# Two-layer transformer kernel, table added by TensorE: loads by step, later output products, bias of the values in bf16

## The chip, the cores and the metric

One core of a Trainium2 chip runs the whole program. The metric is the device time of one execution in microseconds (us). A time is the median of several runs; the profile is of one execution, with its own time.

## The reference, cut to what matters

A stream `x` of 16 sequences of 256 tokens, 128 wide, goes through two layers. Each adds an attention of 16 heads (8 wide each) and a routed feed-forward net, both from the same normalised input.

```
xn = layernorm(x)
# layer 0: causal attention, clipped scores; one expert of 8 per token, 512 slots each
s  = clip(q @ k.T * 8**-0.5, -10, 10) + causal mask;  a0 = softmax(s) @ v @ Wout.T
x  = x + a0 + gate * (W[e] @ xn + b[e])
xn = layernorm(x)
# layer 1: 38 offsets between query and key, a table pos_bias[offset, head], biased q, k, v, a gate
s  = q @ k[n - offset] * 8**-0.5 + pos_bias;  a1 = (softmax(s) @ v * sigmoid(gate)) @ Wout.T + bout
x  = x + a1 + (two of 8 experts, gelu, 512 hidden) + (shared expert)
```

## The kernel before, in words

Every engine has its program, written out by hand; the order of the work on an engine is the order in the code, and semaphores tie the engines together. The attention of a layer runs over 8 steps of two sequences (blocks) each: `body(s)` in layer 0, `body1(s)` in layer 1, with `n = 2 * s` the first block of the step. A step works on its two blocks and prepares the queries, keys and values of the next step.

**Queries and keys.** `turn(s+1)` (L1356) transposes the normalised tokens on TensorE, `project(s+1)` (L1362, L1363) makes q in the PSUM tile `psA` and k in `psB`. Both are split in three bf16 parts: ScalarE takes the high part (L1161 to L1168), VectorE the middle (`split`, L678 to L683), GpSimd the low one (`low`, L533). SyncE writes the parts to a scratch in DRAM (`spread`, L311: four DMAs a step, each after the low parts), waits until they have landed, and reads them back as 48 rows on each half of the partitions (`load(n)`, L335: for each block 12 DMAs of 24, 16 or 8 rows of 4 KB). The rows of `GROUPS` say which part stands in which row of q and of k, so that one bf16 matmul over 48 rows sums six products of parts. There are three buffers of a block for q and for k (`QKB`). Behind the first load, SyncE also brings tables and weights to the chip and fills slots (L353, L371, L287); the lines of the position table (L276) are written to DRAM ahead of all that, as the seventh and eighth DMA.

**Scores.** A block has five units of scores (1024 columns of a PSUM pair each). In layer 0 `score(n, i)` (L1408) fills `psS[0]` and `psS[1]` in turn, ScalarE takes the exponential (L1194), VectorE clips it (`clip`, L694), and `weigh(n, 0..2)` (L1445, fp32) sums values and denominators in `psN`. In layer 1 each block first has `rank(m, i)` (L1612, and the table by L1619), whose row maxima VectorE takes in `maxima` (L905) and `negate`; `turn_maxima` (L1635) transposes them, ScalarE copies them out (`maxima_out`, L1272) and SyncE puts them as three more rows behind q (`load_maxima`, L348). Then `score1(n, i)` (L1408, the table by L1582) is final and ScalarE takes its exponential (L1282). `ranked` units share `psS[0]`: `rank` of a unit waits for `maxima` of the unit before. TensorE adds the table in all units (`ADDED = ()`).

**Behind the scores.** `finish(u, n)` on VectorE waits for `weigh(n, 2)`, takes the reciprocal (L704, L706) and makes `heads` (L710); `out_project(u, n)` (L1454) on TensorE waits for that; `add_out(n)` (L716) adds the product to the stream. In layer 1 `stream` (L876) adds the expert's output of layer 0, `moments_of` and `normalise` prepare the tokens of the next step but one. `values1` makes v in `psB` and `psA`, its bias with a matmul of one row in fp32:

```python
pe.matmul(ps[rows, 0:T], one_row[:], bias_v[:, h2].rearrange("a b d -> a (b d)"), start=True, stop=False,
          skip_group_check=True)
```

**Between the stages.** After layer 0's last routing step `slots0()` on VectorE gives the slots of the tokens, and GpSimd scatters them with 32 indirect DMAs (`scatter0`, L563); the expert products of layer 0 and the first block of layer 1 follow. `slots1()` and 64 indirect DMAs (L610) do the same after layer 1's attention; then come the experts of layer 1 and the sum.

Of the kernel before, what the change touches and what calls it, by code (L numbers as in the profile page):

```python
# [19 lines left out]
P = 128  # L20
# [11 lines left out]
GROUPS = (((0, 0, 0), (0, 1, 2)), ((1, 1), (0, 1)), ((2,), (0,)))  # L32
# [10 lines left out]
QKB, VB = 3, 4  # L43
# [20 lines left out]
def build(nc, x, wqkv0, wout0, wg0, w_exp0, b_exp0, wqkv1, bqkv1, wout1, bout1, wgate1, bgate1, pos_bias,  # L64
          gate_w, gate_b, w1, b1, w2, b2, ws1, bs1, ws2, bs2, out):

    scr_q = nc.dram_tensor("scr_q", (4, 3, P, T), BF16, kind="Internal").ap()
    scr_k = nc.dram_tensor("scr_k", (4, 3, P, T), BF16, kind="Internal").ap()
# [6 lines left out]
    with ctx:  # L75
# [17 lines left out]
        bias_v = sb("bias_v", [1, 2, NB, BLK])  # L93
        one_row = sb("one_row", [1, BLK])
# [6 lines left out]
        tables = sb("tables", [P, 5 * TW])  # L101
# [52 lines left out]
        smax = sb("smax", [P, PAIRS, NB])  # L154
        mrest = sb("mrest", [P, PAIRS, NB])
        mparts = sb("mparts", [P, 3, PAIRS, NB], BF16)
        mT = sb("mT", [3 * NB * PAIRS, P], BF16)
# [15 lines left out]
        qs = [sb(f"qs{u}", [P, PAIRS, T], BF16) for u in range(QKB)]  # L173
        ks = [sb(f"ks{u}", [P, PAIRS, T], BF16) for u in range(QKB)]
# [21 lines left out]
        qk_in = [sem(f"qk_in{u}") for u in range(QKB)]  # L196
# [14 lines left out]
        combined = sem("combined")  # L211
# [55 lines left out]
        def _(sp):  # L267
# [6 lines left out]
            sp.wait_ge(lines_done, 1)  # L274
            for a in range(2):
                sp.dma_start(bass.AP(tensor=scr_line.tensor, offset=scr_line.offset + a * H * BLK * (LINE + 1),  # L276
                                     ap=[[BLK * (LINE + 1), H], [LINE + 1, BLK], [1, LINE - 1]]),
                             bass.AP(tensor=tables[:].tensor, offset=tables[:].offset + a * LINE,
                                     ap=[[5 * TW, H], [0, BLK], [1, LINE - 1]])).then_inc(lines_in, 16)

# [21 lines left out]
            def spread(step):  # L302

                if step >= 2:
                    for n in (2 * step - 4, 2 * step - 3):
                        sp.wait_ge(qk_in[n % QKB], 192 * (n // QKB + 1))
                at = step - NS * layer[0]
                for n, (scr, w) in enumerate(((scr_q, "q"), (scr_k, "k"))):
                    sp.wait_ge(lo_done, 2 * step + n + 1)
                    for u in range(2):  # L310
                        sp.dma_start(scr[2 * (step % 2) + u].rearrange("i p t -> p i t"),  # L311
                                     parts[w][:, :, u * T:(u + 1) * T]).then_inc(scratch_in, 16)
                if layer[0]:
                    sp.dma_start(scr_x[at], xnT[:]).then_inc(xnT_kept, 16)
                sp.wait_ge(scratch_in, 64 * (step + 1))
# [7 lines left out]
            def load(n):  # L323

                if n >= QKB:
                    sp.wait_ge(scored, UNITS * (n - QKB + 1))
                for j, (scr, to) in enumerate(((scr_q, qs), (scr_k, ks))):
                    row = 0
                    for group in GROUPS:
                        which = group[j]  # L330
                        step_of_parts = P * T * (which[1] - which[0] if len(which) > 1 else 0)
                        rows = DK * len(which)
                        for h2 in range(2):
                            at = BLK * h2 + row
                            sp.dma_start(to[n % QKB][at:at + rows, :, :].rearrange("r a t -> r (a t)"),  # L335
# [84 lines left out]
            def body1(s, first, last):  # L420
                n = 2 * s
                if not last:
                    keep(s + 1)
                    spread(s + 1)
                    load(n + 2)
# [1395 lines left out]
```

## Time and profile before

| what | value |
|---|---|
| time, median of 3 runs | 1243.44 us (1242.85 to 1244.11) |
| profiled execution, its own time | 1240.27 us |
| span of its profile | 1238.5 us |
| TensorE busy | 913.5 us, 74% |
| VectorE busy | 525.1 us, 42% |
| ScalarE busy | 329.1 us, 27% |
| GpSimd busy | 285.5 us, 23% |
| mean granted TensorE clock | 0.884 |

The span is what the profile shows of one execution; 1.8 us lie around it. [...] In a row of a timeline, the bracket at the end is the idle time of the engine ahead of the row and what ended it. SPq is SyncE's queue: the time that issuing a DMA takes there.

### The profile page before, as it was taken

The page shows a single profiled execution, that of the slowest core. Times are in us where ns is not written, and L with a number is a line of the kernel's source. Part 1 is how long each engine was busy: PE and PEld are TensorE (multiplying, and loading weights), DVE is VectorE, ACT ScalarE, POOL GpSimd, SP SyncE. Part 2 cuts the span into 40 slices and gives each one's busy share as a digit, 9 for nine tenths or more (in the row PEclk, how much of TensorE's full clock was granted, in tenths as well). Part 3 has the DMA queues.
Part 4 walks back from the last instruction along what each step waited for, and adds up shares of the span by engine and source line. Part 5 has one row for each costly group of instructions (what it writes and reads, how often), then busy time and mean ns, then how long its engine had stood idle before and what let it go on. Part 6 is the DMA issues. An engine that isn't in the chain of part 4 may idle for free.

```text
span 1238.5 us, 28419 instructions
## 1 busy us (share of the span) xinstructions
PE 913.5 (74%) x11746; PEld 693.6 (56%) x11746; DVE 525.1 (42%) x1139; ACT 329.1 (27%) x555; POOL 285.5 (23%) x276
## 2 busy tenths in 40 slices
PE   3356777777514488989898989898683399999990
PEld 2234555555413366666766666666462288888660
DVE  5154859767603334444444444443631022222342
ACT  1223433444201022222222222222130143434330
POOL 3011406111653201111101010000177200000675
PEclk9977877989757578999999999999897599999995
DMA  6683333333133311121212111111021366666332
GB/s 86 138 201 110 114 99 116 106 112 111 44 121 94 94 44 57 45 62 49 62 35 68 49 60 47 53 46 53 13 64 52 97 186 196 189 191 179 83 109 71
DMA packets 135267, 114.81 MB, mean 93 GB/s; under 512 B 15661, under 2 KB 115706, under 8 KB 135162
## 3 DMA queue, kind: packets, MB, share of 16 engines
q1 hardware_dynamic: 129018, 100.68, 28.9%
q0 software_dynamic: 6144, 12.60, 3.5%
q8 instruction: 83, 1.36, 0.5%
q14 instruction: 22, 0.18, 0.0%
HBM read 68.28 MB, written 40.36 MB: 88 GB/s over the span
## 4 chain that ended last, share of the span: by engine, by line
PE 40%; SPq 14%; POOL 14%; DVE 13%; issue 10%; DMA 8%; ACT 1%; POOLq 0%; DVEq 0%; ACTq 0%
PE psN L1445 7%; POOL x_slots L610 5%; PE psS L1619 5%; SPq L335 5%; POOL tables L631 5%; PE psS L1582 5%; PE psS L1408 4%; DMA tables<-in_L_ffn_w 4%; PE psS L1612 4%; PE psN L1770 3%; POOL x_slots L563 3%; SPq L284 2%; PE psS L1586 2%; DVE rden L704 2%; DVE granules L905 2%
## 5 line engine op out<-in xcount | busy, mean ns | idle before, releaser
L905 DVE TENSOR_REDUCE granules<-psS 128x16 f32<-128x1024 f32 x80 | 97.7, 1222 | 245.3 <-PE psS L1619 209.1
L1282 ACT ACTIVATE wide_all<-psS 128x1024 f32<-128x1024 f32 x80 | 81.9, 1024 | 299.3 <-PE psS L1582 265.0
L1408 PE MATMUL psS<-qs,ks 48*64 48x256 bf16 (+7 forms) x2048 | 108.6, 247 | 47.1 <-DMA ks<-scr_k 43.3
L1445 PE MATMUL psN<-wide_all,vals 128*32 128x192 f32 (+3 forms) x2048 | 134.5, 341 | 4.5 <-DVE wide_all L694 4.5
L694 DVE SCALAR_TENSOR_TENSOR wide_all<-wide_all,cap 128x1024 f32<-128x1024 f32 x80 | 107.4, 1358 | 70.9 <-ACT wide_all L1194 70.8
L1445 PE MATMUL psN<-wide_all,ones_pad 128*32 128x192 f32 (+3 forms) x2048 | 128.3, 334 | 0.0
L1408 PEld LDWEIGHTS psS<-qs,ks 48*64 48x64 bf16 (+1 forms) x2048 | 88.9, 114 | 69.2 <-DMA ks<-scr_k 36.5
L1194 ACT ACTIVATE wide_all<-psS 128x1024 f32<-128x1024 f32 x80 | 80.9, 1024 | 132.6 <-PE psS L1408 132.4
L533 POOL TENSOR_TENSOR q_parts<-q_rest,q_parts 128x512 bf16<-128x512 f32 x16 | 18.6, 1162 | 410.7 <-DVE q_parts L683 410.7
L631 POOL DMA_INDIRECT tables<-y_slots,slots_at x64 | 61.5, 960 | 198.7 <-DMA y_slots<-tables 179.5
L1332 ACT ACTIVATE wide_all<-psS,tables 128x256 f32<-128x256 f32 x160 | 63.0, 475 | 142.9 <-PE psS L1760 95.0
L1582 PE MATMUL psS<-tables,ident 128*128 128x256 bf16 (+2 forms) x1152 | 97.6, 240 | 0.0
L1582 PEld LDWEIGHTS psS<-tables,ident 128*128 128x128 bf16 x1152 | 85.0, 99 | 7.6
L1445 PEld LDWEIGHTS psN<-wide_all,vals 128*32 128x32 f32 x2048 | 61.5, 120 | 46.5 <-issue 22.1
L1445 PEld LDWEIGHTS psN<-wide_all,ones_pad 128*32 128x32 f32 x2048 | 66.9, 123 | 24.4 <-issue 9.5
L610 POOL DMA_INDIRECT x_slots<-XN,slots_at x64 | 62.0, 969 | 77.7 <-DVE slots_at L988 58.5
L1770 PE MATMUL psN<-tables,wide_all 128*128 128x128 f32 x640 | 79.6, 278 | 0.0
L1760 PE MATMUL psS<-tables 128*128 128x256 f32 x320 | 77.5, 387 | 0.0
L1770 PEld LDWEIGHTS psN<-tables,wide_all 128*128 128x128 f32 x640 | 74.5, 192 | 1.5
L1619 PE MATMUL psS<-tables,ident 128*128 128x256 bf16 (+2 forms) x768 | 74.2, 251 | 0.0
L1612 PE MATMUL psS<-ks,qs 48*64 48x128 bf16 (+3 forms) x1024 | 54.4, 245 | 19.4 <-DMA ks<-scr_k 10.5
L1612 PEld LDWEIGHTS psS<-ks,qs 48*64 48x64 bf16 x1024 | 43.9, 112 | 39.1 <-DVE granules L905 15.5
(241 smaller groups left out, 1178.5 us busy)
## 6 DMA issues: line engine op xcount, KB each, us to landing
tables<-in_L_ffn_w SPq DMA_DIRECT2D x80, 256.0 KB, 3.0
scr_q<-q_parts SPq DMA_DIRECT2D x32, 192.0 KB, 2.1
scr_k<-k_parts SPq DMA_DIRECT2D x32, 192.0 KB, 2.2
qs<-scr_q SPq DMA_DIRECT2D x64, 96.0 KB
ks<-scr_k SPq DMA_DIRECT2D x64, 96.0 KB
x_slots<-ones_sq SPq DMA_DIRECT2D x8, 640.0 KB, 3.9
tables<-x_slots SPq DMA_DIRECT2D x40, 128.0 KB, 2.4
y_slots<-tables SPq DMA_DIRECT2D x40, 128.0 KB, 3.0
```

Of the source, the lines that this page charges most:

```text
L610: pool.indirect_dma_start(x_slots, bass.IndirectOffsetOnAxis(ap=slots_at[:, k, t:t + 1], axis=0), XN[:, t, :], None).then_inc(slots_in, 16)
L631: pool.indirect_dma_start(picked[:, t, k, :], None, y_slots, bass.IndirectOffsetOnAxis(ap=slots_at[:, k, t:t + 1], axis=0))\
L694: dve.scalar_tensor_tensor(out=to, in0=to, scalar=CLIP_LO, in1=top, op0=ALU.max, op1=ALU.min).then_inc(clipped, 1)
L905: dve.tensor_reduce(out=granules[:, 16 * i:16 * (i + 1)], in_=psS[0][:].rearrange("p a (g c) -> p (a g) c", c=BLK), axis=AX.X, op=ALU.max) ...
L1194: act.activation(probs[i].rearrange("p (a c) -> p a c", a=2), psS[(UNITS * n + i) % 2][:], ACT.Exp, scale=SCALE).then_inc(exp_done, 1)
L1282: act.activation(probs[i].rearrange("p (a c) -> p a c", a=2), psS[1][:], ACT.Exp).then_inc(exp_done, 1)
L1408: last = pe.matmul(ps[r:r + BLK, w, at:at + width], kb[r:r + rows, p, BLK * b:BLK * (b + 1)], qb[r:r + rows, p, BLK * b:T], start=(w not i ...
L1445: last = pe.matmul(psN[u][VW * g:VW * (g + 1), to:to + width], stationary, probs[i][:, from_:from_ + width], start=(k == 0 and b == 0 and ...
L1582: last = pe.matmul(psS[1][:, w, at:at + T - BLK * b], ident16[:], key_parts[:, k, pair_of(i, w), 0:T - BLK * b], start=False, stop=True, s ...
L1612: pe.matmul(psS[0][r:r + BLK, w, at:at + width], qb[r:r + HROWS, p, BLK * b:BLK * (b + 1)], kb[r:r + HROWS, p, 0:width], start=(w not in b ...
L1619: last = pe.matmul(psS[0][:, w, at:at + width], ident16[:], query_parts[:, k, p, T - width:T], start=False, stop=True, skip_group_check=True)
L1770: last = pe.matmul(psN[u][:, t * D:(t + 1) * D], wide[u][:, c * SLOTS + t * P:c * SLOTS + (t + 1) * P], block_bufs["w2", u][:, c * D:(c + ...
```

## The change

- **Layout and loads.** `spread` writes each part as soon as it is there, in 12 DMAs a step, straight into the rows in which q and k are wanted, a part that is wanted three times three times (`PLACES`). `load(step)` then brings both blocks of a step with four DMAs of 48 rows of 8 KB. There are two buffers of a step in place of three of a block. `spread` no longer waits for loads.
- **Start.** VectorE normalises the first tokens ahead of its constants. The keys' rows of ones are set once by GpSimd. SyncE writes the position lines (still two DMAs, the same bytes) only behind `load(0)` and the load of the remaining tokens.
- **Output products.** In layer 0 `out_project(1, n - 1)` moves from ahead of `turn` to behind `score(n, 4)`, `out_project(0, n)` behind `score(n + 1, 4)`, `add_out` and the last routing steps accordingly. In layer 1 `weigh(n - 1, 1)` and `(n - 1, 2)` move to the next step, `project`, `gate` and `values1` come a unit earlier, and both output products later.
- **VectorE in layer 1.** Three `maxima` stand ahead of `split` and `finish`, and `add_out` behind `negate`.
- **Maxima and biases.** `turn_maxima` has four matmuls of 24 rows in place of one of 96, into `psA` or `psB` in turn. The values' bias is a bf16 matmul of three rows.

```diff
--- before.py
+++ after.py
-GROUPS = (((0, 0, 0), (0, 1, 2)), ((1, 1), (0, 1)), ((2,), (0,)))
+PLACES = {"q": ((0, 3, 1), (4, 2, 1), (3, 1, 1)), "k": ((1, 3, 2), (2, 2, 2), (0, 1, 1))}
...
-        qs = [sb(f"qs{u}", [P, PAIRS, T], BF16) for u in range(QKB)]
+        qs = [sb(f"qs{u}", [P, PAIRS, SC], BF16) for u in range(2)]
...
             def spread(step):
-                if step >= 2:
-                    for n in (2 * step - 4, 2 * step - 3):
-                        sp.wait_ge(qk_in[n % QKB], 192 * (n // QKB + 1))
-                for n, (scr, w) in enumerate(((scr_q, "q"), (scr_k, "k"))):
-                    sp.wait_ge(lo_done, 2 * step + n + 1)
-                    for u in range(2):
-                        sp.dma_start(scr[2 * (step % 2) + u].rearrange("i p t -> p i t"),
-                                     parts[w][:, :, u * T:(u + 1) * T]).then_inc(scratch_in, 16)
+                for w, scr, n in (("q", scr_q, 0), ("k", scr_k, 1)):
+                    for i, (done, count) in enumerate(((hi_done, 2 * step + n + 1), (mid_done, 2 * step + n + 1), (lo_done, 2 * step + n + 1))):
+                        sp.wait_ge(done, count)
+                        first, copies, stride = PLACES[w][i]
+                        for h2 in range(2):
+                            sp.dma_start(bass.AP(tensor=scr.tensor,
+                                                 offset=scr.offset + (P * (step % 2) + BLK * h2 + DK * first) * PAIRS * SC,
+                                                 ap=[[SC, BLK], [DK * stride * PAIRS * SC, copies], [1, SC]]),
...
-            def load(n):
-                if n >= QKB:
-                    sp.wait_ge(scored, UNITS * (n - QKB + 1))
...
+            def load(step):
+                if step >= 2:
+                    sp.wait_ge(scored, 2 * UNITS * (step - 1))
+                for scr, to in ((scr_q, qs), (scr_k, ks)):
+                    for h2 in range(2):
+                        rows = slice(BLK * h2, BLK * h2 + HROWS)
+                        sp.dma_start(to[step % 2][rows].rearrange("r a t -> r (a t)"), scr[step % 2, rows, :]).then_inc(qk_in[step % 2], 16)
...
@@ -1012,31 +1018,31 @@
                     if ranks:
                         maxima(m, 0)
+                        maxima(m, 1)
                     add_bias(n + u, 0)
                     if ranks:
-                        maxima(m, 1)
+                        maxima(m, 2)
...
+                    if u == 0 and not last:
+                        split(s + 1)
+                    if last and u == 0:
+                        slots1()
                     if not (first and u == 0):
-                        if last and u == 0:
-                            slots1()
                         finish(1 - u, n + u - 1)
-                        add_out(n + u - 1)
...
@@ -1498,36 +1507,39 @@
                 score(n, 2)
-                values_read(n + 2)
-                if n:
-                    out_project(1, n - 1)
-                if not last:
+                if not last:
+                    values_read(n + 2)
                     if n:
                         pe.wait_ge(x_done, n - 1)
                     turn(s + 1)
...
                 score(n, 4)
+                if n:
+                    values_read(n + 2)
+                    if not last:
+                        pe.wait_ge(rest_done, 2 * (s + 1) + 2)
+                    out_project(1, n - 1)
...
```

TensorE's order in `body1` (layer 1) now, for a step that is neither the first nor the last:

```python
rank(m + 1, 0)
turn(s + 1)
weigh(n - 1, 1)
rank(m + 1, 1)
score1(n, 0)
project(s + 1)
weigh(n - 1, 2)
rank(m + 1, 2)
score1(n, 1)
gate(s + 1)
rank(m + 1, 3)
score1(n, 2)
rank(m + 1, 4)
values1(s + 1)
score1(n, 3)
out_project(1, n - 1)
weigh(n, 0)
turn_maxima(m + 1)
score1(n, 4)
...
rank(m + 2, 4)
score1(n + 1, 3)
pe.wait_ge(negT_done, m + 2)
out_project(0, n)
weigh(n + 1, 0)
turn_maxima(m + 2)
score1(n + 1, 4)
```

SyncE's queue for one step of layer 0, first as it was and then as it is (`scr_` is the scratch, `qs` and `ks` the tiles that the score matmuls read; the first numbers of a shape are the rows):

```order
L321 DMA XN<-xn 128x512
L311 DMA scr_q<-q_parts 128x3x256 x2
L311 DMA scr_k<-k_parts 128x3x256 x2
L335 DMA qs<-scr_q 24x1x2048 x2
L335 DMA qs<-scr_q 16x1x2048 x2
L335 DMA qs<-scr_q 8x2048 x2
L335 DMA ks<-scr_k 24x1x2048 x2
L335 DMA ks<-scr_k 16x1x2048 x2
L335 DMA ks<-scr_k 8x2048 x2
```

```order
L320 DMA XN<-xn 128x512
L306 DMA scr_q<-q_parts 64x3x512 x2
L306 DMA scr_q<-q_parts 64x2x512 x2
L306 DMA scr_q<-q_parts 64x512 x2
L306 DMA scr_k<-k_parts 64x3x512 x2
L306 DMA scr_k<-k_parts 64x2x512 x2
L306 DMA scr_k<-k_parts 64x512 x2
L329 DMA qs<-scr_q 48x4096 x2
L329 DMA ks<-scr_k 48x4096 x2
```

The stores have become 12, the loads ahead of a step's first score four; before, each block had twelve of its own.

TensorE in a step of layer 0, from the third unit `score(n, 2)` on, as it was and as it is:

```order
L1408 MATMUL psS<-qs,ks 64x256 x4
L1408 MATMUL psS<-qs,ks 64x192 x4
L1408 MATMUL psS<-qs,ks 64x64 x4
L1454 MATMUL psB<-wT,heads 128x128 x2
L1356 MATMUL psA<-ident,xn 128x128 x4
L1408 MATMUL psS<-qs,ks 64x256 x4
...
L1362 MATMUL psA<-xnT,wT 128x512
L1363 MATMUL psB<-xnT,wT 128x512
```

```order
L1417 MATMUL psS<-qs,ks 64x256 x4
L1417 MATMUL psS<-qs,ks 64x192 x4
L1417 MATMUL psS<-qs,ks 64x64 x4
L1365 MATMUL psA<-ident,xn 128x128 x4
L1417 MATMUL psS<-qs,ks 64x256 x4
...
L1371 MATMUL psA<-xnT,wT 128x512
L1372 MATMUL psB<-xnT,wT 128x512
L1417 MATMUL psS<-qs,ks 64x128 x16
L1463 MATMUL psB<-wT,heads 128x128 x2
```

The output product stood ahead of the transposes; it now stands behind the projections and the fifth unit.

VectorE in the second half of a step of layer 1, as it was and as it is (`granules` are the maxima of a unit):

```order
L905 TENSOR_REDUCE granules<-psS 128x16 x2
L701 SCALAR_TENSOR_TENSOR rden<-eg,psN 128x256
L704 RECIPROCAL rden<-rden 128x256
L710 TENSOR_TENSOR heads<-psN,rden 128x256
L716 TENSOR_TENSOR X<-X,psA 128x256
L876 SCALAR_TENSOR_TENSOR X<-acc,gate,X 128x128 x4
L869 COPY slots_s<-slots_at 128x4
L646 BN_STATS stats<-X 128x6 x4
```

```order
L896 TENSOR_REDUCE granules<-psS 128x16 x3
L693 SCALAR_TENSOR_TENSOR rden<-eg,psN 128x256
L696 RECIPROCAL rden<-rden 128x256
L702 TENSOR_TENSOR heads<-psN,rden 128x256
L867 SCALAR_TENSOR_TENSOR X<-acc,gate,X 128x128 x4
L860 COPY slots_s<-slots_at 128x4
L638 BN_STATS stats<-X 128x6 x4
L640 MEMSET unused 128x1
L642 BN_AGGR moments<-stats 128x2 x4
L644 TENSOR_SCALAR var_eps<-moments 128x4
L896 TENSOR_REDUCE granules<-psS 128x16
```

The third maximum has moved ahead of the reciprocal, the sum into the stream (L716) has left this place, and the fourth maximum stands behind the whole run.

## Rows read from the trace of the kernel before

**Rows 1.** Timeline of TensorE, layer 0: first scores of steps, an output product (start, us).

```profile
100.73 1.06 PE L1408 MATMUL psS<-qs,ks 48*64 48x256 bf16 x12 [19.22 <-DMA ks<-scr_k]
...
134.02 0.63 PE L1408 MATMUL psS<-qs,ks 48*64 48x256 bf16 x12 [2.05 <-DMA ks<-scr_k]
...
143.31 0.68 PE L1454 MATMUL psB<-wT,heads 128*128 128x128 f32 x4 [3.02 <-DVE heads L710]
...
166.81 1.06 PE L1408 MATMUL psS<-qs,ks 48*64 48x256 bf16 x12 [3.16 <-DMA ks<-scr_k]
...
303.80 0.63 PE L1408 MATMUL psS<-qs,ks 48*64 48x256 bf16 x12 [2.46 <-DMA ks<-scr_k]
```

**Rows 2.** Chain of waits, the step from 134 us on (start, us, what).

```profile
148.02 0.61 ACT q_parts L1163
...
151.41 2.09 POOL k_parts L533
...
164.56 2.21 DMA ks<-scr_k
```

**Rows 3.** Timeline of SyncE's queue, and the page's DMA issues for the position lines.

```profile
156.73 3.60 SPq L335 DMA_DIRECT2D qs<-scr_q  x6
...
61.90 6.64 SPq L353 DMA_DIRECT2D tables<-scr_line  x4
...
86.87 0.56 SPq L321 DMA_DIRECT2D XN<-xn  x1
```

```profile
scr_line<-tables SPq DMA_DIRECT2D x2, 1276.0 KB, 22.5
```

**Rows 4.** Stretches: engines' busy us, TensorE clock, DMA share, GB/s (the last three).

```profile
20.00:24.00 4.00, 4.00 (x18) 1.46 (x19) 1.14 (x3) 1.19 (x2) 0.49 (x1) 1.00 0.90 96
...
74.00:76.00 2.00, 0.00 (x0) 0.00 (x0) 1.97 (x3) 0.47 (x2) 0.00 (x0) 1.00 1.15 207
...
135.00:136.00 1.00, 1.00 (x13) 0.44 (x8) 1.00 (x5) 0.72 (x1) 0.00 (x0) 0.50 1.03 290
```

**Rows 5.** Timeline of GpSimd: the first low part of k.

```profile
25.21 1.16 POOL L533 TENSOR_TENSOR k_parts<-k_rest,k_parts 128x512 bf16<-128x512 f32 x1 [0.55 <-DVE k_parts L683]
```

**Rows 6.** Timeline of TensorE, layer 1, within one step of 61.4 us.

```profile
548.15 0.71 PE L1454 MATMUL psA<-wT,heads 128*128 128x128 f32 x4 [1.90 <-DVE heads L710]
...
553.15 0.63 PE L1612 MATMUL psS<-ks,qs 48*64 48x256 bf16 x12 [0.74 <-DVE granules L905]
...
554.70 0.63 PE L1408 MATMUL psS<-qs,ks 51*64 51x256 bf16 x12
...
556.70 0.63 PE L1612 MATMUL psS<-ks,qs 48*64 48x128 bf16 x16
...
560.96 0.26 PE L1635 MATMUL psB<-ident,mparts 128*96 128x128 bf16 x1 [0.79 <-DVE mparts L930]
...
594.02 0.23 PE L1635 MATMUL psB<-ident,mparts 128*96 128x128 bf16 x1 [1.22 <-ACT vals L1183]
```

**Rows 7.** Chain of waits: the reciprocal that comes once a step; and a stretch of a step.

```profile
669.39 1.76 DVE rden L704
...
730.81 1.76 DVE rden L704
```

```profile
534.00:536.00 2.00, 2.00 (x15) 0.60 (x17) 0.00 (x0) 0.76 (x1) 0.00 (x0) 0.56 0.42 125
```

**Rows 8.** Groups by shape of one step of layer 1 (busy us, mean ns of one).

```profile
L704 DVE RECIPROCAL rden<-rden 128x256 f32<-128x256 f32 x2 | 3.5, 1752 | 0.1
...
L876 DVE SCALAR_TENSOR_TENSOR X<-acc,gate,X 128x128 f32<-128x128 f32 x4 | 1.1, 346 | 0.0
L646 DVE BATCH_NORM_STATS2 stats<-X 128x6 f32<-128x128 f32 x4 | 0.9, 277 | 0.0
```

**Rows 9.** Timeline of GpSimd: first scatter of layer 0 and of layer 1.

```profile
317.03 1.21 POOL L563 DMA_INDIRECT x_slots<-XN,slots_at  x1 [24.92 <-DVE slots_at L820]
...
890.24 1.04 POOL L610 DMA_INDIRECT x_slots<-XN,slots_at  x1 [58.53 <-DVE slots_at L988]
```

More of the change, by code:

```diff
@@ L527, in _ @@
                 last = pool.memset(vals[u][:], 0.0)
+            for u in range(2):
+                last = pool.memset(ks[u][:].rearrange("p a t -> p (a t)").bitcast(F32), TWO_ONES)
             last.then_inc(consts, 1)
@@ L724, in _ @@
             last.then_inc(ones_done, 1)
-            for u in range(QKB):
-                last = dve.memset(ks[u][:], 1.0)
-            last.then_inc(ones_done, 1)
-            dve.memset(one_row[:], 1.0)
+            dve.memset(ones3[:], 1.0).then_inc(ones_done, 1)
             for e in range(E):
@@ L824, in body @@
                 clip(n, 0)
+                if n >= 2:
+                    add_out(n - 2)
                 clip(n, 1)
-                if last:
-                    slots0()
                 if n:
@@ L830, in body @@
                 clip(n, 2)
-                if n:
-                    add_out(n - 1)
+                if last:
+                    slots0()
                 clip(n, 3)
@@ L1027, in body1 @@
                     if ranks:
-                        maxima(m, 2)
+                        maxima(m, 3)
                     add_bias(n + u, 2)
-                    if u == 0 and not last:
-                        split(s + 1)
                     if u and s + 2 < 2 * NS:
@@ L1034, in body1 @@
                     if ranks:
-                        maxima(m, 3)
-                    add_bias(n + u, 3)
-                    if ranks:
                         maxima(m, 4)
                         negate(m)
+                    if not (first and u == 0):
+                        add_out(n + u - 1)
+                    add_bias(n + u, 3)
                     add_bias(n + u, 4)
@@ L1369, in value_product @@
                     if biased_too:
[L1370 removed]
+                        pe.matmul(ps[rows, 0:T], ones3[:], bias_v[:, h2].rearrange("a b d -> a (b d)"), start=True, stop=False,
                                   skip_group_check=True)
@@ L1407, in score_unit @@
                         r = BLK * h2
-                        last = pe.matmul(ps[r:r + BLK, w, at:at + width], kb[r:r + rows, p, BLK * b:BLK * (b + 1)],
-                                         qb[r:r + rows, p, BLK * b:T], start=(w not in begun), stop=True, skip_group_check=True)
+                        last = pe.matmul(ps[r:r + BLK, w, at:at + width], kb[r:r + rows, p, t0 + BLK * b:t0 + BLK * (b + 1)],
+                                         qb[r:r + rows, p, t0 + BLK * b:t0 + T], start=(w not in begun), stop=True, skip_group_check=True)
                     begun.add(w)
@@ L1526, in body @@
                 score(n + 1, 4)
-                if routes_now(s):
-                    pe.wait_ge(x_done, n + 1)
-                    pe.wait_ge(routing, ONEHOT_AT)
-                    count_tokens(rt[0])
+                if not last:
+                    values_read(n + 3)
+                out_project(0, n)
             steps(body)
```

221 lines of the change are left out of this document (117 added, 104 removed).

## Prediction

> **What bounds the kernel now.** I read the page for the stages, then the chain of waits, then each engine's timeline inside one step of each stage. Four stretches matter.
>
> At the start SyncE's queue is the path. The reader sees in the timeline of the queue that the table loads go out at 61.90 and the tokens of the second step only at 86.87 [rows 3], and that TensorE stands idle for 19.22 us until step 1's keys are there at 100.73 [rows 1].
>
> In layer 0 each step waits for its own loads: 134.02 to 166.81 is 32.8 us, and seven first scores show a wait of 2 to 3 us that a load ends [rows 1]. The chain inside that step: first output product at 143.31 after 3.02 us of waiting for VectorE [rows 1], high part of q at 148.02 (14.0 after the step's start), low part of k ready at 153.50 (151.41 and 2.09), then stores, 12 load issues of 0.6 us [rows 3] and the last landing at 166.77 [rows 2].
>
> In layer 1 TensorE is the path: the once-a-step reciprocal comes every 61.42 us (669.39, 730.81) [rows 7]. TensorE idles in it five times: 1.90 for `heads`, 0.74 for a maximum, 0.79 for the split maxima, 1.90 for `heads` again (at 575.38, like the row at 548.15), 1.22 for ScalarE's copy of the values [rows 6], 6.55 us in all. After the last of them the granted clock is 0.56 for a while [rows 7].
>
> Both attention stages end for the rest of the program when the slots are known: GpSimd's scatters begin at 317.03 and 890.24 [rows 9] and cover what is left of the attention. So terms are counted up to these two moments. After 890 the change touches nothing that is waited for.
>
> **The start: +10 us.** The first low part of k was ready at 26.4 [rows 5]; its stores and loads stood behind the position lines. Now they don't: I put the first scores near 38, from 55.5. But no one gains from this, since step 1 needs the same queue. The position lines now follow 1.57 MB of loads and 1.5 MB of tokens. Loads begin at 29, end at 38, tokens at 43; two line stores of 1276 KB at the 96 GB/s that they ran at [rows 3, 4] take 27 us, to 70. SyncE waits for them at 71, where before it passed at 61.90. The table loads no longer queue behind the tokens, which gives 4 back: step 1's tokens go out near 92, from 86.87. From there 12 stores in place of 4 cost 4 more: step 1 starts near 110. Bounds: +3 if the lines run beside the loads, +15 if the fills jam too. This is the term with which the change works against itself: 20 us of early scores, hidden behind a later wait.
>
> **Layer 0, six steps from 100.73 to 303.80: -16 us.** Transposes no longer stand behind the output product (3.02 and 0.68). Part is lost because `weigh(n, 0)` ahead of the projections now waits for its clip: high part of q at +10.8, from +14.0. VectorE has the reciprocal (1.75 us) ahead of `split`, so k's low part is ready 6.2 later, from 5.5. Twelve stores at 0.5 to 0.6 each start when the high part is there; the last is issued at 7 and lands at 10. Then four issues and 1.57 MB (96 rows of 8 KB, twice). What these cost is not shown, and is the widest term. Nearest rows: table loads of 64 rows ran at 207 GB/s with every DMA engine full, a mix with 128-row transfers at 290, the lines at 96 [rows 4]. I take 200, as these loads too fill one half of the partitions at a time: 8 us, plus 1.2 ahead. So 10.8 + 10 + 9.2 = 30.0 us a step; 27.4 at 290, 38 at 96. TensorE's and VectorE's own work of a step I estimate at under 28 us, since they wait at every step start for the load. Six steps took 203.1 us, 33.8 each, two of them lengthened by GpSimd's table work, which stays; I take 2.7 off each.
>
> [...]
>
> **Slots of layer 0: +5.** `slots0` now stands behind the reciprocal (1.75 and two short ones) and a third clip: 18 after the step's start, from 13.2 (303.80 to 317.03) [rows 1, 9]. **Opening of layer 1: +1.5**, from the same stores and loads.
>
> **Layer 1: -20 us.** A rank unit is 1.55 us, a final unit 2.00 (553.15, 554.70, 556.70) [rows 6]. All five waits go: both output products have a unit or more behind `finish`, and 4 to 7 us of products lie between the fifth rank unit and `turn_maxima`. What is late next is the maximum: `finish` (1.75 and two short ones, an estimate of 2.6), and in the second half `stream` (1.1) and the moments (0.9 and 0.5) [rows 8], now run between the third and the fourth maximum. The fourth is done 1.3 + 5.4 + 1.2 = 7.9 after the third rank unit; TensorE wants it after 2.00 + 1.55 + 2.00 = 5.55: a wait of 2.4. In the first half `split` and `finish` make it 7.8 against 6.5: 1.2. The bias in bf16 in place of fp32, less three more matmuls of the maxima, I estimate at under 0.5 gained, by the 0.23 of one such matmul [rows 6]. Per step 6.55 - 3.6 + 0.45 = 3.4; seven steps 24. Back go 4 in the last: two `weigh` and a third maximum now stand ahead of `slots1`. The slow stretch (0.56) I leave as it is, since TensorE will still idle at places. The loads of the next step end some 30.6 us into the step, where their first rank unit wants them at 30.7: no wait at 200 GB/s, but no slack.
>
> **Sum:** 10 - 16 + 5 + 1.5 - 20 = -19.5 us against the profiled execution's 1240.27: 1220.8. That execution lies 3.2 under the median of the runs, so **1224**.
>
> **The rivals.**
> *A, both stages better: 1190.* Loads run at 290 GB/s (2.6 off the start, the opening and six steps: 21) and layer 1's clock stays full (1.85 us a step, 13). For: fewer idle spots. Against: 207 for the nearest shape [rows 4].
> *B, slower: the step's load becomes the wait of both layers: 1255.* A pair of blocks now waits for all four loads, and these for all twelve stores. Every microsecond above 8 is paid eight times ahead of layer 1 and, past 1 us, six times in it. At 9.9 us (160 GB/s) the gain of 19.5 is gone; at 10.8 it is 12 us slower; at 130 GB/s 1275. For: rates of 96 to 125 stand in the trace. Against: those had other limits. [...]
> *C, the burst on VectorE: 1240.* If ScalarE's parts reach `split` late, `finish` and the fourth maximum move out too, and TensorE's wait reaches the old 6.55. Decides from 3 us more of waits a step. Against: in the slow stretch ScalarE is busy 0.76 of 2.00 us [rows 7].
>
> **How the numbers follow.** Forecast 0.40 (its own range 1208 to 1238, from the bounds of start and steps); A 0.27; B 0.20; C 0.13. A measurement of this kernel tells some 0.2% (2.5 us) from no change. Faster: 0.40 + 0.27, half of C, a little of B: 0.75. Within 0.2%: 0.08. Slower: most of B and of the worst start: 0.17. The range 1190 to 1258 takes in A's and B's values.
>
> **What would show it.** Right: step 1's first scores near 110 with an idle time ahead of over 40 us; steps of layer 0 of 29 to 31 us with a load at the end of the wait; no wait of `out_project` for `heads`; in layer 1 one period of about 58 us, with waits of rank units for `granules` of 2.4 and 1.2 us; scatters near 313 and 873. Wrong: first rank units waiting for `ks` in layer 1 (B), a period under 57 (A) or over 60 (C), or a start at 100 or below.

## The result and the profile after

The changed kernel takes **1266.93 us** (median of 4 runs, 1264.54 to 1272.71) against 1243.78 us for the kernel before (4 runs): ratio 1.0193, interval 1.0157 to 1.0228. It is slower by 23 us, where I had forecast 19.5 us less. The profiled execution took 1264.54 us, its span is 1262.8 us, so the two profiles are 24.3 us apart.

First the page of the changed kernel: busy time of the engines, the clock in 40 slices (in tenths of the full one), and the chain that ended last by line.

```profile
PE 895.4 (71%) x11762; PEld 688.2 (55%) x11762; DVE 521.9 (41%) x1143; ACT 333.2 (26%) x555; POOL 289.8 (23%) x278
...
PEclk9956788878857568999998999999897599999996
...
DMA ks<-scr_k 12%; SPq L306 8%; PE psN L1454 7%; POOL x_slots L602 5%; POOL tables L623 5%; PE psS L1631 5%; DMA tables<-in_L_ffn_w 4%; PE psN L1790 3%; DMA scr_k<-k_parts 3%; PE psS L1624 3%; PE psS L1594 3%; POOL x_slots L555 3%; PE psS L1417 2%; DMA scr_line<-tables 2%; DVE granules L896 2%
```

TensorE has 18 us less to do than before, and the kernel is longer: the time went into waiting. The chain by line says for what: the load of the keys' rows (`DMA ks<-scr_k`) holds 12% of the span.

The timeline of TensorE has the places that answer to [rows 1] (start and length in us, and in the bracket the idle time ahead and what ended it): first scores of steps 0, 1, 2, 3 and 7, and the first rank unit of layer 1.

```profile
40.84 1.92 PE L1417 MATMUL psS<-qs,ks 48*64 48x256 bf16 x24 [12.22 <-DMA ks<-scr_k]
...
110.22 1.06 PE L1417 MATMUL psS<-qs,ks 48*64 48x256 bf16 x12 [37.67 <-DMA ks<-scr_k]
...
143.23 1.06 PE L1417 MATMUL psS<-qs,ks 48*64 48x256 bf16 x12 [6.14 <-DMA ks<-scr_k]
...
176.69 1.06 PE L1417 MATMUL psS<-qs,ks 48*64 48x256 bf16 x12 [7.98 <-DMA ks<-scr_k]
...
312.59 1.06 PE L1417 MATMUL psS<-qs,ks 48*64 48x256 bf16 x12 [9.22 <-DMA ks<-scr_k]
...
437.90 1.06 PE L1624 MATMUL psS<-ks,qs 48*64 48x256 bf16 x12 [15.97 <-DMA ks<-scr_k]
```

And GpSimd's first scatters of the two layers, which answer to [rows 9]:

```profile
330.97 1.27 POOL L555 DMA_INDIRECT x_slots<-XN,slots_at  x1 [35.99 <-DVE slots_at L809]
...
912.24 1.04 POOL L602 DMA_INDIRECT x_slots<-XN,slots_at  x1 [64.17 <-DVE slots_at L994]
```

Read against the places of before, stretch by stretch:

| stretch | before, us | after, us | difference | forecast |
|---|---|---|---|---|
| start to step 1's first scores | 100.73 | 110.22 | +9.5 | +10 |
| six steps of layer 0 | 203.1 | 202.4 | -0.7 | -16 |
| step 7's first scores to the scatter | 13.2 | 18.4 | +5.2 | +5 |
| scatter to first rank unit of layer 1 | 100.1 | 106.9 | +6.9 | +1.5 |
| first rank unit to the scatter of layer 1 | 473.2 | 474.3 | +1.2 | -20 |
| from there to the end | 348.3 | 350.6 | +2.3 | 0 |

Two terms are right to half a microsecond. The two that were to bring the gain, layer 0 and layer 1, brought none. The 2.3 us behind the last scatter are not explained.

### The profile page after: what moved, and what is told of

It is laid out like the page before. It is cut to its first block, busy times and chain, and to the rows that moved or that the text cites. A ratio compares the mean times of both kernels' runs of the same rounds, so it can differ in the third digit from the quotient of the medians.

```text
span 1262.8 us, 28271 instructions
## 1 busy us (share of the span) xinstructions
PE 895.4 (71%) x11762; PEld 688.2 (55%) x11762; DVE 521.9 (41%) x1143; ACT 333.2 (26%) x555; POOL 289.8 (23%) x278
## 4 chain that ended last, share of the span: by engine, by line
PE 29%; DMA 23%; SPq 16%; POOL 13%; DVE 10%; issue 8%; ACT 1%; POOLq 0%; DVEq 0%; ACTq 0%
DMA ks<-scr_k 12%; SPq L306 8%; PE psN L1454 7%; POOL x_slots L602 5%; POOL tables L623 5%; PE psS L1631 5%; DMA tables<-in_L_ffn_w 4%; PE psN L1790 3%; DMA scr_k<-k_parts 3%; PE psS L1624 3%; PE psS L1594 3%; POOL x_slots L555 3%; PE psS L1417 2%; DMA scr_line<-tables 2%; DVE granules L896 2%
## 5 line engine op out<-in xcount | busy, mean ns | idle before, releaser
L1454 PE MATMUL psN<-wide_all,vals 128*32 128x192 f32 (+3 forms) x2048 | 131.9, 333 | 8.2 <-DVE wide_all L686 8.2
L1454 PE MATMUL psN<-wide_all,ones_pad 128*32 128x192 f32 (+3 forms) x2048 | 123.4, 324 | 0.0
L623 POOL DMA_INDIRECT tables<-y_slots,slots_at x64 | 61.4, 959 | 201.0 <-DMA y_slots<-tables 181.8
L525 POOL TENSOR_TENSOR q_parts<-q_rest,q_parts 128x512 bf16<-128x512 f32 x16 | 18.5, 1156 | 372.5 <-DVE q_parts L675 372.5
L1454 PEld LDWEIGHTS psN<-wide_all,ones_pad 128*32 128x32 f32 x2048 | 65.2, 120 | 22.2 <-issue 7.5
```

The source lines that it names most:

```text
L623: pool.indirect_dma_start(picked[:, t, k, :], None, y_slots, bass.IndirectOffsetOnAxis(ap=slots_at[:, k, t:t + 1], axis=0))\
L1454: last = pe.matmul(psN[u][VW * g:VW * (g + 1), to:to + width], stationary, probs[i][:, from_:from_ + width], start=(k == 0 and b == 0 and ...
```

## Where the time went inside a step

SyncE's queue in the step of layer 0 that begins at 143.23 (start and issuing time, us):

```profile
155.46 3.87 SPq L306 DMA_DIRECT2D scr_q<-q_parts  x6
159.37 4.41 SPq L306 DMA_DIRECT2D scr_k<-k_parts  x6
165.63 1.41 SPq L329 DMA_DIRECT2D qs<-scr_q  x2
167.08 0.89 SPq L329 DMA_DIRECT2D ks<-scr_k  x2
```

Counted from 143.23: the high part of q is taken at +11.6 (forecast +10.8), the last store is issued at +20.5 (forecast +17.8), the first load goes out at +22.4 (forecast +20.8), the next first scores stand at +33.5 (forecast +30.0). So 1.6 us of the miss lie ahead of the load, and the load itself takes 11.1 us where I had put 9.2. In the six other steps of layer 0 the same stretch, from the first load issue to the first scores, is 11.3 to 12.2 us. In layer 0 the slot fills (640 and 256 KB) and the tokens (256 KB) are issued right behind the loads (at 168.01, 168.48 and 170.25 in this step) and land 9.5 to 10.7 us later, with the DMA engines 98% busy from 168 to 174; so these steps alone do not show what the load costs by itself. Layer 1 has no fills, and there the stretch is 10.9 to 12.2 us in all seven steps. In the kernel before, the first block's 12 loads took 9.0 to 10.1 us from first issue to first scores in layer 0.

In layer 1, TensorE's waits inside one step were five, 6.55 us in all [rows 6]. Now a step has three, two for maxima and one for the keys of the next step:

```profile
515.17 0.64 PE L1624 MATMUL psS<-ks,qs 48*64 48x128 bf16 x16 [2.12 <-DVE granules L896]
...
542.81 0.64 PE L1624 MATMUL psS<-ks,qs 48*64 48x128 bf16 x16 [1.02 <-DVE granules L896]
...
556.46 0.63 PE L1624 MATMUL psS<-ks,qs 48*64 48x256 bf16 x12 [2.73 <-DMA ks<-scr_k]
```

All five old waits are gone, as forecast, and the two new ones for maxima are there with 2.12 and 1.02 us (forecast 2.4 and 1.2). But the first rank unit of the next step waits for its keys in all seven steps, 6.49, 2.73, 4.87, 4.54, 3.78, 4.38 and 2.66 us. 2.12 + 1.02 + 4.21 (the mean of the seven) is 7.35 us, more than the five waits that left. Counted from the first half's reciprocal to the same one a step later, steps took 61.5 us before and take 61.0 now (mean of six, without the first step). The rest of TensorE's work in a step has become a little shorter.

In the step that begins at 523.27 with its first rank unit the first load goes out at +22.2, and TensorE has nothing left to do from +30.5 on (forecast 30.7), but the keys are there only at +33.2 (forecast 30.6).

Stretches of the timeline while the loads of a step run alone in layer 1, with nothing else of size on the DMA engines (busy us of each engine, then granted clock, DMA share and GB/s):

```profile
486.00:494.00 8.00, 2.83 (x54) 1.60 (x46) 0.00 (x0) 1.61 (x2) 0.00 (x0) 1.00 0.89 143
...
548.00:555.00 7.00, 5.74 (x95) 3.94 (x92) 0.42 (x1) 2.82 (x4) 0.00 (x0) 1.00 0.96 167
```

The last two numbers say that the DMA engines are busy for 89 to 96% of the time and move 143 to 167 GB/s. I had taken 200.

## The experiments

Each was timed in three rounds beside the kernel before on the same chip (1240 to 1242 us there). Times are medians.

**e1, position lines ahead again.** The wait for `lines_done` and the two line stores go back to their old place, ahead of the late weights.

```diff
             sp.dma_start(X[:, ST:2 * ST, :], x_tiles[:, ST:2 * ST, :]).then_inc(x_rest, 16)
+            sp.wait_ge(lines_done, 1)
...
```

> The changed kernel, with the position lines stored again as the first thing behind the first weights, ahead of the stores and loads of step 0; nothing else differs. Theory (the queue at the start is a cost of its own): step 1's first scores near 101 us in place of 110.2, everything behind it 9 us earlier, the time near 1258 us. Rival (the start is hidden, since layer 0 is paced by something that does not begin earlier): step 1 near 110 or the gain gone by the scatter, 1267 us.

1266.24 us, step 1 at 112.63: the rival. With the lines ahead, the late weights jam behind them until 48 us and step 0's scores come at 70.8 in place of 40.84, but step 1 stands where it stood. Step 1's stores and loads are queued behind the line stores both times: its first load goes out at 98.87 in the changed kernel and at 101.90 in e1.

**e2, one load over 112 rows.** Each tensor's two loads of 48 rows become one that also takes the 16 rows between them.

```diff
-                    for h2 in range(2):
-                        rows = slice(BLK * h2, BLK * h2 + HROWS)
-                        sp.dma_start(to[step % 2][rows].rearrange("r a t -> r (a t)"), scr[step % 2, rows, :]).then_inc(qk_in[step % 2], 16)
+                    rows = slice(0, BLK + HROWS)
+                    sp.dma_start(to[step % 2][rows].rearrange("r a t -> r (a t)"), scr[step % 2, rows, :]).then_inc(qk_in[step % 2], 16)
```

> The changed kernel, with each tensor of a step loaded by one DMA over 112 rows of 8 KB (rows 0 to 111, 16 of them filler) in place of two over 48 rows each: 917 KB for 786 KB. Theory (a transfer that fills only one half of the partitions is slow by that, the measured 12.2 us from the first issue to the first rank unit): the same stretch falls to some 9 us, the waits for ks in layer 1 (2.7 to 6.5 us) go nearly, layer 0's steps take 30 to 31 us in place of 33.6; about 1228 us. Rival (bytes alone set it, at 150 GB/s): 17% more bytes cost 1.7 us a step, 15 steps, 1290 us.

1224.35 us, 43 less, with 17% more bytes. (The filler rows are written to the scratch once, at the start; the first load goes out at 32.10, from 29.19.) The stretch of e2 that answers to the ones above:

```profile
472.00:478.00 6.00, 3.13 (x62) 1.83 (x54) 0.00 (x0) 1.76 (x3) 0.00 (x0) 0.99 0.87 244
```

The DMA engines are no busier than in the changed kernel (0.87) and move 244 GB/s instead of 143 to 167. From the first issue to the first rank unit it is 8.5 to 10.1 us in the seven steps of layer 1, where the changed kernel needs 10.9 to 12.2. The waits for keys shrink there to 0.8 to 4.4 us, and layer 0's steps take 31.9 us, somewhat more than expected.

**e9, 112 rows in four DMAs.** Control for e2, which had halved the number of DMAs too: columns are split, rows are not. The edit is shown against e2.

```diff
-                    sp.dma_start(to[step % 2][rows].rearrange("r a t -> r (a t)"), scr[step % 2, rows, :]).then_inc(qk_in[step % 2], 16)
+                    for c in range(2):
+                        sp.dma_start(to[step % 2][rows].rearrange("r a t -> r (a t)")[:, c * half:(c + 1) * half],
+                                     scr[step % 2, rows, c * half:(c + 1) * half]).then_inc(qk_in[step % 2], 16)
```

> The changed kernel, each tensor of a step loaded by two DMAs over 112 rows, half of the columns each (4 KB a row): four DMAs a step as in the changed kernel, and the bytes and rows of the kernel with one load of 112 rows. If the rows that a transfer reaches made that one fast: the same 1224 us, within 5. If the halved number of DMAs did: 1250 to 1267 us.

1236.99 us (10 runs, 1231.77 to 1244.98), between the two expectations: 30 us of e2's 43. Its loads take 9.0 to 10.5 us in layer 1, nearly e2's, at 225 GB/s:

```profile
475.00:481.00 6.00, 2.97 (x58) 1.71 (x50) 0.00 (x0) 1.61 (x2) 0.00 (x0) 1.00 0.82 225
```

Each of its four DMAs is about as large as one of the changed kernel (448 and 384 KB), so neither number nor size explains these 30 us; what differs is the rows that one transfer reaches (and the pieces of a row, 4 KB for 8 KB). What the other 13 us of e2 are was not separated; e9's pieces are 4 KB, e2's 8 KB, and e2 has half the DMAs.

**e3, loads by block.** Eight DMAs a step, each row in 8 pieces of 512 bytes, a semaphore for each block.

```diff
-            def load(step):
+            def load(step, u):
...
-                        sp.dma_start(to[step % 2][rows].rearrange("r a t -> r (a t)"), scr[step % 2, rows, :]).then_inc(qk_in[step % 2], 16)
+                        sp.dma_start(to[step % 2][rows, :, u * T:(u + 1) * T],
+                                     scr[step % 2, rows, :].rearrange("r (a t) -> r a t", a=PAIRS)[:, :, u * T:(u + 1) * T])\
+                          .then_inc(qk_in[2 * (step % 2) + u], 16)
```

> The changed kernel, with the loads of a step made block by block (eight DMAs of 384 KB / 2, each row in 8 pieces of 512 bytes, a semaphore for each block), so that the first block's scores wait for half of the bytes only. Theory (what costs is that a pair of blocks waits for all of the step's bytes): waits for ks in layer 1 go (4.2 us a step, 29 us), layer 0's steps fall by 4 to 5 us until VectorE or TensorE sets them, the opening by 5; about 1210 us. Rival (pieces of 512 bytes halve the rate, so that the first block comes when all came before): no gain, 1267 us or more, and a second wait at the next block.

1201.1 us, 66 less than the changed kernel: as expected, 9 better. TensorE's waits in layer 1:

```profile
567.39 0.63 PE L1630 MATMUL psS<-ks,qs 48*64 48x128 bf16 x16 [1.02 <-DVE granules L902]
578.66 0.63 PE L1630 MATMUL psS<-ks,qs 48*64 48x256 bf16 x12 [0.33 <-DMA ks<-scr_k]
595.91 0.63 PE L1630 MATMUL psS<-ks,qs 48*64 48x128 bf16 x16 [2.12 <-DVE granules L902]
```

The wait for keys is 2.43 us at the first of the seven steps, 0.33 at one more and none at the others, and a step takes 56.9 us (mean of six). Steps of layer 0 take 30.3.

**e13, the same transfers, the old wait.** e3 had changed the form of the transfers too. Here block 0's scores wait for block 1's loads as well.

```diff
                     pe.wait_ge(qk_in[n % 4], 64 * (n // 4 + 1))
+                    if n % 2 == 0:
+                        pe.wait_ge(qk_in[n % 4 + 1], 64 * (n // 4 + 1))
```

> The kernel with loads by block (eight DMAs, pieces of 512 bytes), but the first block's scores and rank units wait for the second block's loads too, as in the changed kernel. If the gain of 66 us came from waiting for half of the bytes only: it is gone, 1260 to 1272 us. If it came from the form of the transfers (smaller pieces, more DMAs): 1201 us stay.

1264.01 us. The whole gain of e3 is gone, within 3 us of the changed kernel. It came from what TensorE waits for, and the smaller pieces neither cost nor brought anything to speak of (1264.01 against 1266.93). With e2 this gives two ways out of one wait, a shorter load or a wait for half of it; their gains (43 and 63 us) overlap and do not add up: e7 below has both and ends only 5 us lower.

**e4 and e5, one part of the change each.** e4 is the changed kernel with stores, scratch, buffers and loads of before; e5 is the kernel before with the new ones (and the four matmuls of the maxima, which their layout needs).

```diff
-GROUPS = (((0, 0, 0), (0, 1, 2)), ((1, 1), (0, 1)), ((2,), (0,)))
+PLACES = {"q": ((0, 3, 1), (4, 2, 1), (3, 1, 1)), "k": ((1, 3, 2), (2, 2, 2), (0, 1, 1))}
...
-                    load(n + 2)
+                    load(s + 1)
                 load_maxima(n + 1 - B)
                 if not last:
-                    load(n + 3)
                     load_maxima(n + 2 - B)
```

(This is e5 against the kernel before; e4 is the same the other way round, in the changed kernel.)

> The changed kernel with the stores, the scratch, the three buffers and the 24 loads a step of the kernel before; the new start, the new order on TensorE and VectorE, the bf16 bias and the maxima stay. Theory (the new layout ate what the new order gained): layer 1's period 57 to 58 us, no wait for ks there; layer 0's steps at or below 32 us; about 1228 us. Rival (the order itself gains nothing, or loses): period 61 us, time 1255 us or more.

> The kernel before, with the new layout only: 12 stores and four loads a step, two buffers of a step, and (as the layout needs it) the maxima turned in four matmuls of 24 rows. Start, order of TensorE and VectorE and the fp32 bias are those of before. If the layout costs the same in either order (1266.9 less 1199.8, from the changed kernel and the one with the old loads): 1310 us. If it costs most in layer 1, where the new order wants the first rank unit earlier: layer 0's steps 38 us in place of 33.8, no or small waits for ks in layer 1, 1280 us. If the layout is harmless and only the new order makes it hurt: 1243 us.

| | old loads | new loads | loads cost |
|---|---|---|---|
| old order | 1243.8 | 1311.7 (e5) | +68 |
| new order | 1199.8 (e4) | 1266.9 | +67 |
| order gives | -44 | -45 | |
| six steps of layer 0, old order | 203.1 | 233.0 | +30 |
| six steps of layer 0, new order | 179.2 | 202.4 | +23 |
| one step of layer 1, old order (e5: mean of five) | 61.5 | 65.1 | +3.6 |
| one step of layer 1, new order | 57.0 | 61.0 | +4.0 |

The two parts add up: 1311.7 was expected as 1310 from the other three. (Time of before as in the first comparison, 1240 to 1242 beside the experiments.) The start stands with the order in this table; step 1's first scores are at 107.80 in e4 and 108.60 in e5. Two rows of e4 show waits that are left without the new loads. In layer 0 the first scores still wait 1.9 to 4.8 us for keys from step 2 on; in layer 1 the waits for maxima are left (2.12 here, 1.02 in the first half), and keys are waited for at two of the seven steps only.

```profile
136.48 1.06 PE L1428 MATMUL psS<-qs,ks 48*64 48x256 bf16 x12 [2.03 <-DMA ks<-scr_k]
...
538.16 0.63 PE L1635 MATMUL psS<-ks,qs 48*64 48x128 bf16 x16 [2.12 <-DVE granules L907]
```

**e6, lines behind step 1.** The line stores, the table loads, the first fill and the late weights stand behind step 1's stores and loads.

```diff
                     load(s + 1)
+                    if s == 0:
+                        sp.wait_ge(lines_done, 1)
...
+                        sp.wait_ge(lines_in, 32)
+                        load_table(query_table, 1, query_table_in)
+                        load_table(key_table, 0, key_table_in)
+                        sp.wait_ge(consts, 5)
+                        fill_slots(0)
...
```

> The changed kernel, with the line stores, the table loads, the first fill and the late weights behind the stores and loads of step 1. Theory (step 1 is late because SyncE stands on the 27 us of the line stores and on what follows them): step 1's first scores at 72 to 78 us in place of 110, of which step 2 gives some back, since its stores now queue behind the same 27 us; step 2 near 115 in place of 143; about 1240 us. Rival (layer 0 is paced by something else from the first step on, as moving the lines ahead changed nothing): step 2 within 3 us of 143, 1265 us.

1256.83 us, 10 less. Step 1 comes at 73.76, as expected, but step 2 at 136.98 and not 115:

```profile
73.76 1.06 PE L1417 MATMUL psS<-qs,ks 48*64 48x256 bf16 x12 [10.93 <-DMA ks<-scr_k]
...
136.98 1.06 PE L1417 MATMUL psS<-qs,ks 48*64 48x256 bf16 x12 [20.85 <-DMA ks<-scr_k]
```

SyncE stands on the landing of the lines until 93.6 and issues tables, fill and weights until 113; step 2's stores queue behind that. Of 36 us gained at step 1, 6 are left at step 2.

**e7, blocks over 112 rows.** e2 and e3 together.

```diff
-                        rows = slice(BLK * h2, BLK * h2 + HROWS)
+                    rows = slice(0, BLK + HROWS)
```

> The kernel with loads by block, each tensor of a block now one DMA of 112 rows (8 pieces of 512 bytes a row) in place of two of 48 rows. If the partitions that a transfer reaches set its time also for half a step: the first block lands 1 to 2 us earlier, layer 0's steps 28.5 us in place of 30, about 1190 us. Rival (with half the bytes the fixed part rules, and 17% more bytes cost as much as the spread gives): 1201 us, or up to 1210.

1196.17 us (1188.6 to 1202.8), 5 less than e3: the expected direction at half the size, but within the spread of the two kernels' runs, so a gain is not shown.

**e8 and e10, VectorE in the second half of a step of layer 1.** On top of e3. e8 takes the fourth maximum directly behind `finish`. e10 takes the fifth and `negate` there too, and puts `stream`, `moments_of` and `normalise` behind them.

```diff
-                    if u and s + 2 < 2 * NS:
-                        stream(s + 2 - NS)
-                        moments_of(s + 2)
                     if ranks:
                         maxima(m, 3)
...
                         negate(m)
+                    if u and s + 2 < 2 * NS:
+                        stream(s + 2 - NS)
+                        moments_of(s + 2)
```

(This is e10.)

> The kernel with loads by block, and in the second half of a step of layer 1 VectorE takes the fourth maximum directly behind the reciprocal and heads, ahead of the stream and the moments. Theory (TensorE's wait of 2.12 us at the fifth rank unit is this run of VectorE's): the wait is gone, layer 1's period 55.2 us in place of 57.3, about 1186 us. Rival (the wait only moves to the split maxima or to the next load): period 57.3, 1201 us.

> The kernel with loads by block, and in the second half of a step of layer 1 the fourth and fifth maximum and their split directly behind the reciprocal; stream and moments stand behind the split. Theory (moving the fourth maximum alone only handed the wait of 2 us on to the split maxima): both waits go, the period is 55.3 us in place of 57.4, about 1187 us. Rival (the tokens of the next step come late instead, and TensorE waits at the transposes): period 57 or more, 1200 us.

e8: 1199.92 us, nothing gained. The wait moved, as its rival said:

```profile
596.79 0.39 PE L1655 MATMUL psB<-ident,mparts 128*24 128x128 bf16 x4 [1.96 <-DVE mparts L927]
```

2.12 us at the fifth rank unit have become 1.96 at the split maxima. With both maxima and their split ahead (e10) it is 1182.57 us, 18.5 less than e3, and what is left in most steps is this:

```profile
593.14 0.63 PE L1371 MATMUL psA<-ident,xn 128*128 128x128 f32 x4 [0.38 <-DVE xn L667]
611.22 0.63 PE L1630 MATMUL psS<-ks,qs 48*64 48x128 bf16 x16 [1.02 <-DVE granules L902]
```

**e11 and e12, the parts together.** e11: loads by block over 112 rows, e10's order, lines behind step 1's loads, tables, fills and late weights behind step 2's. e12: the same with the old stores and loads.

```diff
                     load(s + 1, 0)
                     load(s + 1, 1)
+                    if s == 0:
+                        sp.wait_ge(lines_done, 1)
...
+                    if s == 1:
+                        sp.wait_ge(lines_in, 32)
+                        load_table(query_table, 1, query_table_in)
...
```

> Loads by block over 112 rows, stream and moments late, and at the start the line stores behind the loads of step 1, their landing waited for only behind the loads of step 2, with table loads, two fills and the late weights. Theory: step 1 at 71 us, step 2 near 103 in place of 137.7, step 3 at 135; 30 us less from the start, 5 from the rows, 14 from the moments: about 1153 us. Rival (the line stores' 27 us delay step 2's own stores and loads, as they share the DMA engines, and GpSimd gets its table late): step 3 near 155, 1175 us.

> The same start and order of VectorE, with the stores, buffers and 24 loads a step of the kernel before. If the layout no longer matters once the first block alone is waited for: within 8 us of the kernel with loads by block over 112 rows. If its 24 issues of 0.6 us load SyncE's queue so that something behind them is late: 10 us and more slower.

1171.44 us (ratio to before 0.9445, 0.9416 to 0.9473) and 1172.05 us (0.9437, 0.9412 to 0.9461): both 5.6% faster than the kernel before, and no different from each other. The start again gave less than hoped; in e11 step 3 comes at 154.41, the time that its rival had:

```profile
112.50 0.63 PE L1430 MATMUL psS<-qs,ks 48*64 48x256 bf16 x12 [1.28 <-DMA ks<-scr_k]
...
154.41 1.06 PE L1430 MATMUL psS<-qs,ks 48*64 48x256 bf16 x12 [8.69 <-DMA ks<-scr_k]
```

SyncE's queue has the reason. Behind step 2's loads it issues the tables, three pairs of fills and the late weights, and only then step 3's tokens and stores:

```profile
137.14 0.94 SPq L320 DMA_DIRECT2D XN<-xn  x1
138.13 4.37 SPq L306 DMA_DIRECT2D scr_q<-q_parts  x6
```

The high part of q had been there since 123.5. GpSimd would not have allowed much less: it waits 27.84 us for the table and then splits it for 8 us, and the low parts of step 3, first of q, stand behind that. But they are done at 135.1, 3 us before the first store:

```profile
123.64 2.02 POOL L548 CAST tables<-tables 128x2048 bf16<-128x2048 f32 x1 [27.84 <-DMA tables<-scr_line]
125.74 4.12 POOL L550 TENSOR_TENSOR tables<-tables 128x2048 f32<-128x2048 f32 x1
129.93 1.97 POOL L552 CAST tables<-tables 128x2048 bf16<-128x2048 f32 x1
131.86 2.14 POOL L538 TENSOR_TENSOR q_parts<-q_rest,q_parts 128x512 bf16<-128x512 f32 x1
```

## Why the prediction was wrong, step by step

**The step that failed** is the price of the step's load: "I take 200 ... 8 us, plus 1.2 ahead". In place of 9.2 us it is 11.1 to 12.2 in layer 0 and 10.9 to 12.2 in layer 1, 11.8 in the mean. The text had the consequence written down and gave it 0.20: rival B said that at 9.9 us without the 1.2, or 160 GB/s, the gain is gone. 143 to 167 GB/s were measured. Rival B also has the rule: every microsecond above 8 is paid eight times, and past 1 us six times more. With 10.6 (11.8 less 1.2) that makes 30 of the 43 us by which the forecast missed. The rest lies ahead of the load, as below. (At 10.8 the same rule gives 14 us more than before, not the 12 that stand in the text.)

The rate was taken from the wrong neighbour. The table loads' 207 GB/s [rows 4] was a row of a short stretch, and I said of the lower rates that "those had other limits". The 160 GB/s of rival B had no row behind it; the stretches came out on both sides of it, at 143 and 167. e2 went up to 244 GB/s and e9 to 225 with the DMA engines no busier (0.87 and 0.82, from 0.89 and 0.96): the rate changed with the rows that one transfer reaches. Why it does was not shown. How much of the cost is the rate and how much the number and form of the transfers no run separates either, but e4 and e5 show the sum of it all: with the new stores and loads the kernel takes 67 to 68 us more in either order.

**What made the size so dear** is not the rate alone. e3 and e13 show that 63 us, against these 67, hang on what the first block waits for: in the changed kernel a pair of blocks waits for the last byte of both. Before, only the first block's 12 loads stood ahead of a step's first score. The prediction saw this ("A pair of blocks now waits for all four loads") but only counted it in rival B.

**The slack in layer 1.** "The loads of the next step end some 30.6 us into the step, where their first rank unit wants them at 30.7: no wait at 200 GB/s, but no slack" was right in its arithmetic. With no slack, the 2 to 3 us of a mis-sized load and what came ahead of it are all wait, 4.2 us in the mean of seven steps, and it ate the gain of layer 1 whole. Its other parts held: without the load a step takes 57.0 us (e4), 58 was forecast, and 2.12 and 1.02 stand for 2.4 and 1.2. Behind three of the seven waits (6.49, 4.87 and 4.54 us) the first rank unit takes 1.06 us in place of 0.63: the granted clock is 0.50 from 495.3 to 500.0, against 1.00 from 556.4 to 561.0 behind the wait of 2.73. This was not in the sum. The period of 61.0 was named as a sign of rival C (over 60), but its cause is B's: the waits are for `ks`.

**Layer 0.** -16 forecast, -0.7 measured. In the step shown 1.9 us are the load; 1.6 stand ahead of it, half of that in the high part, which is taken at +11.6. The step's first 6.8 us, behind a wait of 6.14, ran at a granted clock of 0.55; in the same step of e4, behind a wait of 2.03, it is 0.77, and the high part is taken at +10.4. `out_project` no longer waits for `heads`, as forecast, but 1.3 to 1.6 us for VectorE's reading of `psB` (`k_rest`), which the prediction did not have. The order alone (e4) gives 24 us in six steps, more than was forecast for order and loads together; I had the part that gains too small and the part that loses smaller still.

**The start.** +10 forecast, +9.5 measured, but not by its own working. I put 5 us on SyncE's wait for the lines. The tokens of step 1 go out at 88.73, from 86.87 [rows 3], so that is 1.9; 7.6 us are the stretch from there to the first scores, 21.5 in place of 13.9: 5.4 ahead of the first load, where twelve stores stand in place of four, and 2.2 in the load. The idle time ahead is 37.67 us, not over 40. That moving the lines is neither good nor bad was shown by e1.

**Slots of layer 0** (+5 forecast, +5.2 measured) was right as worked. **Opening of layer 1**: +1.5 forecast. From the first transposes to the first rank unit it is 26.2 us, from 20.9, +5.4: 2.7 ahead of the first load, again with the twelve stores, and 2.7 in the load, with the whole step in place of one block to wait for.

Rivals A and C are out: no step is at 27 to 28 us in layer 0, and the waits of VectorE's burst stayed at what was forecast (2.12 and 1.02 us).

## What to carry to other kernels

Fewer and larger transfers can cost more than they save (here 67 to 68 us, e4 and e5): ask first how much the consumer of the first byte now has to wait for, and keep a semaphore for each piece that it can start on (63 us between e13 and e3). Two transfers of 48 rows each were dearer than one over 112 rows with the gap filled (1266.9 us against 1224.4, e2). Where a forecast leaves no slack at a wait that comes every step, the error of the term ahead of it goes into the time in full (here 4.2 us a step of layer 1), so price the other side of that line first. And an operation moved out of a burst of work must be moved out of the whole burst: e8 gained nothing and e10 18 us.

## What the runs showed of the hardware that was not expected

- A high DMA share did not come with a high rate: 0.89 busy at 143 GB/s in the changed kernel, 0.87 at 244 in e2, for the same data with 16 filler rows more.
- Cutting rows of 8 KB into 16 pieces of 512 bytes, with twice the DMAs, cost nothing measurable (e13, 1264.0 against 1266.9).
- The two line stores ran at nearly one rate in the three places where they stood: 96 GB/s at the start of the kernel before [rows 4], 96 in the changed kernel from 50 to 65, 101 in e6 from 75 to 92, at a DMA share of 0.90, 0.85 and 0.86. In e6 they are in 29.3 us after the first is issued (64.24 to 93.59), where 27 were worked out from the rate; for the first 9 us step 1's loads were still under way. e1 and e6 only moved who waits for them.
